# A macaron block on 8 cores: the second feed-forward keeps up times gate as one f32 number, and the order of work is laid out anew

### What does this kernel compute?

```python
x = L0_attn_hidden_states                       # (2, 2048, 256) f32
x = x + 0.5 * ffn(layernorm(x), w1, w2, w3)     # first feed-forward
x = x + mixer(layernorm(x), ...)                # state-space mixer with a convolution
x = x + 0.5 * ffn(layernorm(x), w1, w2, w3)     # second feed-forward

def ffn(x, w1, w2, w3):                         # w1, w2: (704, 256), w3: (256, 704)
    return bitlinear(sigmoid(bitlinear(x, w1)) * bitlinear(x, w2), w3)
def bitlinear(x, w):
    return matmul(x, quantize(w).T)             # weights become -1, 0 or 1
def quantize(w):
    return clip(round(w / (mean(abs(w)) + 1e-8)), -1, 1)
```

### Which lines change?

In passes 4 and 5 `hid` is written as f32 straight into `hfull`, which has room for all six chunks, and the down product reads it there with an f32 copy of w3, `w3f`. The copy is made once, by ScalarE (`w3wide`, 128x1536). The steps `hhi` (high part) and `hlo` (low part) of these two passes are gone. Passes 0 to 3 compute what they did. The lists of all four compute engines are permuted.

```diff
+        w3f = sb("w3f", [P, CH, HID])
...
-        hsplit.append(split_pair(dead_c.bitcast(F16), CH, half))
+        hfull = dead_c[:, 0:CH * half].rearrange("p (m n) -> p m n", m=CH)
...
         def pe_down(pe, f, m):
-            pe.wait_ge(hlo_ready, CH * f + m + 1)
+            if f < SPLIT:
+                pe.wait_ge(hlo_ready, CH * f + m + 1)
+            else:
+                pe.wait_ge(hid_ready, CH * f + m + 1)
...
                 elif f == SPLIT:
+                    pe.wait_ge(w3f_r, 1)
                     pe.wait_ge(t1_r, TILES)
...
+                if f >= SPLIT:
+                    ins = nc.tensor.matmul(dst, hfull[0:n, m, at:at + P], w3f[0:n, m, :],
+                                           start=(m == 0 and t % 2 == 0), stop=(m == CH - 1), skip_group_check=True)
+                    continue
                 for j in range(2):
-                    ins = nc.tensor.matmul(dst, hsplit[f // SPLIT][j][0:n, m, at:at + P], w3T[0:n, m, :],
+                    ins = nc.tensor.matmul(dst, hsplit[0][j][0:n, m, at:at + P], w3T[0:n, m, :],
...
         def dve_hid(dve, f, m):
             dve.wait_ge(sig_ready, CH * f + m + 1)
-            if CH * f + m >= 2:
-                dve.wait_ge(hlo_ready, CH * f + m - 1)
+            if f < SPLIT:
+                if CH * f + m >= 2:
+                    dve.wait_ge(hlo_ready, CH * f + m - 1)
+            elif f > SPLIT:
+                dve.wait_ge(down_done, CH * (f - 1) + m + 1)
...
-            dst, factor = hid[f // SPLIT][m % 2][0:n, 0:w], sig[f // SPLIT][m % 2][0:n, 0:w]
+            dst = hid[0][m % 2][0:n, 0:w] if f < SPLIT else hfull[0:n, m, :]
...
+            def act_widen_w3(act):
+                act.wait_ge(wq_r, 3)
+                nc.scalar.activation(w3f[:], w3T[:], ACT.Copy).then_inc(w3f_r, 1)
```

Of the order, the head and the tail (VectorE's head, TensorE's tail; before, then after):

```diff
-        stats.F.0 thr.0 aggr.F.0 var.F.0 quant.0 thr.1 quant.1 stats.F.1 aggr.F.1 var.F.1 xlo.0.1 xlo.0.0 thr.2
-        quant.2 stats.F.2 aggr.F.2 var.F.2 stats.F.3 hid.0.0 hid.0.1 hid.0.2 winorm aggr.F.3 var.F.3 hid.0.3
...
+        stats.F.0 aggr.F.0 var.F.0 thr.0 quant.0 stats.F.1 aggr.F.1 var.F.1 thr.1 xlo.0.0 quant.1 xlo.0.1 thr.2
+        stats.F.2 aggr.F.2 var.F.2 hid.0.0 quant.2 hid.0.1 winorm hid.0.2 stats.F.3 hid.0.3 hid.0.4 hid.0.5
...
-        T.4.0 T.4.1 turn.3 up.4.0 up.4.1 out.3 up.4.2 up.4.3 down.4.0 down.4.1 up.4.4 down.4.2 up.4.5
-        T.5.0 T.5.1 down.4.3 down.4.4 up.5.0 up.5.1 down.4.5 up.5.2 up.5.3 down.5.0 up.5.4 up.5.5
-        down.5.1 down.5.2 down.5.3 down.5.4 down.5.5
+        T.4.0 T.4.1 turn.3 up.4.0 up.4.1 out.3 up.4.2 down.4.0 up.4.3 down.4.1 up.4.4 up.4.5 down.4.2 down.4.3
+        T.5.0 T.5.1 down.4.4 down.4.5 up.5.0 up.5.1 up.5.2 down.5.0 up.5.3 up.5.4 down.5.1 up.5.5 down.5.2
+        down.5.3 down.5.4 down.5.5
```

### Where does the old version spend its time?

The page is one execution under the profiler, slowest core; times in us unless marked ns, Lnnn a source line. Parts: engine busy times, 40 slices in busy tenths (PEclk is TensorE's granted clock), DMA queues, the critical chain, the costliest instruction groups (busy, mean ns, idle before and its releaser), DMA issues.

```text
span 258.1 us, 6135 instructions; the slowest of 8 cores (245.8 to 258.1 us)
## 1 busy us (share of the span) xinstructions
PE 210.7 (82%) x1889; PEld 130.7 (51%) x1889; DVE 188.4 (73%) x440; ACT 176.4 (68%) x339; POOL 157.1 (61%) x172
## 2 busy tenths in 40 slices
PE   0467899899999878687779596879997986989693
PEld 0343466365555555364374243555544656678471
DVE  0399646945899956899889999489679687675423
ACT  0466899999947736873787368899799482634541
POOL 4026687899898968863670427056996893042542
PEclk9999999999999968997999888899998996899998
DMA  5995400000000000000000000000000000000002
GB/s 128 261 351 160 75 5 0 0 3 0 3 3 0 0 3 1 1 4 0 0 4 0 0 1 0 4 0 3 1 3 3 4 0 5 3 3 3 0 0 85
DMA packets 9312, 7.20 MB, mean 28 GB/s; under 512 B 4736, under 2 KB 8512, under 8 KB 9280
## 3 DMA queue, kind: packets, MB, share of 16 engines
q1 hardware_dynamic: 9280, 6.81, 9.7%
HBM read 6.28 MB, written 0.52 MB: 26 GB/s over the span
## 4 chain that ended last, share of the span: by engine, by line
PE 49%; issue 16%; DVE 16%; ACT 11%; DMA 4%; POOL 3%; DVEq 1%; ACTq 0%; SPq 0%; POOLq 0%
PE bank L492 14%; PE bank L514 7%; PE bank L638 6%; DMA x<-x_in 4%; PE bank L684 3%; PE bank L1099 3%; PE bank L1077 2%; DVE xc_light L897 2%; DVE dt_s L829 2%; PE bank L620 2%; DVE statsF L422 2%; PE bank L972 2%; PE bank L1040 2%; ACT shared L983 2%; ACT xn_mixer L459 1%
## 5 line engine op out<-in xcount | busy, mean ns | idle before, releaser
L492 PE MATMUL bank<-shared,w12T 128*128 128x512 f16 x176 | 44.2, 399 | 3.0 <-DVE shared L577 1.6
L638 PE MATMUL bank<-xnT,wi 128*128 128x512 f16 x150 | 36.6, 389 | 2.6 <-DVE seam L870 2.2
L897 DVE SCALAR_TENSOR_TENSOR xc_light<-bank,cw,xc_light 128x509 f32<-128x509 f32 (+2 forms) x45 | 33.4, 742 | 0.1
L592 POOL TENSOR_TENSOR shared<-shared 128x512 f16<-128x512 f32 (+1 forms) x24 | 29.8, 1245 | 3.2 <-ACT shared L586 3.0
L810 POOL TENSOR_TENSOR xc_light<-xc_light,g 128x512 f32<-128x512 f32 x15 | 19.0, 1270 | 18.4 <-ACT g L804 18.4
L492 PEld LDWEIGHTS bank<-shared,w12T 128*128 128x128 f16 x176 | 17.3, 102 | 23.5 <-issue 8.3
L577 DVE SCALAR_TENSOR_TENSOR shared<-bank,shared 128x512 f32<-128x512 f32 (+1 forms) x24 | 16.4, 684 | 13.9 <-ACT shared L568 8.5
L514 PE MATMUL bank<-w3T,shared 128*128 128x256 f16 (+1 forms) x192 | 24.6, 278 | 0.0
L638 PEld LDWEIGHTS bank<-xnT,wi 128*128 128x128 f16 x150 | 14.4, 100 | 19.3 <-issue 5.9
L514 PEld LDWEIGHTS bank<-w3T,shared 128*128 128x128 f16 (+1 forms) x192 | 18.7, 99 | 6.2 <-issue 1.0
L1121 ACT ACTIVATE XB<-xdt 32x128 f32<-32x128 f32 x64 | 19.6, 307 | 1.7 <-PE bank L1077 1.0
(11 more groups left out here) (191 smaller groups left out, 514.0 us busy)
## 6 DMA issues: line engine op xcount, KB each, us to landing
x<-x_in SPq DMA_DIRECT2D x4, 512.0 KB, 11.9
xc<-W_in_in SPq DMA_DIRECT2D x1, 1344.0 KB, 14.1
M<-w1T_in SPq DMA_DIRECT2D x1, 704.0 KB, 6.2
dec<-w2T_in SPq DMA_DIRECT2D x1, 704.0 KB, 10.4
xu<-w3T_in SPq DMA_DIRECT2D x1, 640.0 KB, 11.4
wo<-W_out_in SPq DMA_DIRECT2D x1, 512.0 KB, 6.4
out<-x SPq DMA_DIRECT2D x2, 256.0 KB, 2.2
xu<-w3T_in SPq DMA_DIRECT2D x1, 64.0 KB, 11.2
```

Source lines behind the costliest of these rows:

```text
L492: ins = nc.tensor.matmul(dst[0:n, :], w12T[:, k, col:col + n], xsplit[f][j][:, k, 0:pass_tokens(f)], start=(k == 0 and j == 0), stop=(k == ...
L592: nc.gpsimd.tensor_tensor(low, src, high, ALU.subtract).then_inc(hlo_ready, 1)
L638: ins = nc.tensor.matmul(dst[:], wi16[jw][:, k, col:col + P], xnT[:, jx, k, :], start=(i == 0), stop=(i == len(PRODUCTS) - 1))
L897: ins = nc.vector.scalar_tensor_tensor(out=dst[:, shift:], in0=src[:, 0:UNIT - shift], scalar=cw[:, n, tap:tap + 1], in1=dst[:, shift:], o ...
```

### How fast was the old version?

| | |
|---|---|
| time, median of 3 runs | 257.86 us (255.34 to 258.67) |
| profiled execution, its own time | 259.78 us |
| its span, on the slowest of 8 cores | 258.1 us |
| spans of the 8 cores | 245.8 to 258.1 us |
| busy share: PE, DVE, ACT, POOL | 82%, 73%, 68%, 61% |
| chain that ended last: PE, issue, DVE, ACT | 49%, 16%, 16%, 11% |

### What did the forecast say?

It priced TensorE's work and waits in the second feed-forward, plus one spot in the head: 257.9 + 1.8 (end) - 1.0 (head) = 258.7 us. It then predicted 258.5 us, range 254.0 to 262.5.

### Did it help?

New time over old: 0.968, so faster.

| | before | after |
|---|---|---|
| time, median of 4 runs each | 257.31 us (255.34 to 258.67) | 249.22 us (248.51 to 258.87) |
| ratio, with its 95% interval | 1 | 0.968 (0.961 to 0.975) |
| profiled execution, its own time | 259.78 us | 249.53 us |
| its span, slowest core | 258.1 us | 248.0 us |
| spans of its 8 cores, and their median | 245.8 to 258.1, 250.2 us | 242.5 to 248.0, 245.1 us |

A forecast was written before the change was run, and what follows sets the result against it.

The forecast's parts named there:

- this side: Whole kernel: faster by over 2%, chance 0.09; within 2% had 0.80, slower by over 2% had 0.11.
- For the other permutations I take zero: Order changes other than the head's first sigmoid product: no effect on the time, 0 us, with a wide error.
- 1.8 us more at the end: Second feed-forward, last 26 us: longer f32 products on TensorE, partly offset by idle time and shorter waits, add 1.8 us.
- 0.98 was taken from other f32 products of the same shape: Second feed-forward, TensorE: one chunk as two f32 products takes 0.98 us, against 0.52 us as four in f16.
- part of the longer work falls into the wait before the second half's transposes: Second feed-forward, TensorE: about 2 us of the added 5.5 us fills idle time before the second half's transposes.
- 1.0 us off: Head: VectorE makes the first sigmoid product ahead of the fourth statistics, not 1.08 us after its sigmoid; 1.0 us less.
- The widening of w3 on ScalarE has slack: ScalarE's one copy of w3 to f32: claimed to have slack; no time was added for it.
- a known cost of 5.5 us on one side: Second feed-forward, TensorE: twelve f32 chunks cost 12 x 0.46 = 5.5 us more; unhidden, with no head gain, 263.4 us.

### Why was the prediction wrong?

The change made the kernel 3.2% faster (257.3 to 249.2 us, ratio 0.968, interval 0.961 to 0.975), where 258.5 us and no difference were forecast, with a chance of 0.09 for this side. **The main cause is the new order of the four engines' work, not the f32 number.** With the new order and the old f16 split the kernel took 247.9 us (0.975, interval 0.963 to 0.986); with the f32 number in the old order it took 256.0 us (1.003, interval 0.999 to 1.006). On the median one of the 8 cores, over all executions compared, the order takes off 5.3 us, and the f32 number adds 0.9 us in the old order and 1.0 in the new; that makes the measured 4.3 us (249.7 to 245.4). Another 1.3 us is the slowest core's distance to the median one, which fell from 3.2 to 1.9 us. That adds to 5.6 us; on the chip of the first comparison the times differ by 8.1 us, and which part of the other 2.5 is that chip's is open.

Point by point:

- **"For the other permutations I take zero" is the step that failed.** The prediction priced the order at one spot of the head, and left the 200 us between the head and the tail at nothing, with a wide error and without a reason. Both halves of the order count: used in the mixer's tiles alone (from its first output product to its last), the new order took 3.3 us off the median core (252.2 us in time, though that ratio, 0.990, is not clear of 1); used ahead of the tiles alone it took 1.6 us off (252.1 us in time, 0.988, interval 0.981 to 0.994).
- In the tiles it is one place. Before, VectorE made a mask product of 3.06 us ahead of two decay products that TensorE waited for, and TensorE stood idle for 0.79, 1.21 and 1.26 us in a stretch of 10 us. The change makes the decay products first, and the waits there sum to 0.53 us. In the changed kernel with one TensorE step put back, the wait of 0.79 us returned and the tiles stayed at 21.4 us. With VectorE's steps put back as well, the other two waits returned, the kernel took 252.8 us, and the tiles took 24.2 us on the core that kept the full clock and 26.0 in the median. The trace of before held this: the waits are rows of it, with the 1.21 us put down to VectorE's decay product, and the diff has the two steps in the other order.
- Ahead of the tiles no single step was isolated, and much of the gain came by TensorE's clock. From the third residual addition of the first feed-forward to the mixer's first output product the old order took 110.8 us, 8.2 us of it at the lower granted clock (1.2 of 2.4 GHz; medians of 32 cores of four kernels), the new one 106.7 us with 3.4 us at the lower clock (40 cores of five kernels). Between cores with the same time at the lower clock 1.5 us of these 4.1 us are left, and the other 2.6 us go with the clock. TensorE's idle time in this stretch fell from 19.3 to 17.4 us between before and after. The stage just ahead of it, from the second residual to the third, lost 2.0 us. Which steps of the order shorten the waits and keep the clock up is open.
- The tail, "1.8 us more at the end", was right against the kernel before: from the first up product to the last residual addition the stage takes 25.4 us instead of 23.7. A chunk costs 0.95 to 1.03 us where 0.98 was taken from other f32 products of the same shape. What was right, too, is that part of the longer work falls into the wait before the second half's transposes. Against the kernel with the new order and the f16 split it is only 0.7 us: there the stage took 24.7 us, with 3.4 us at the lower clock on seven of eight cores, and with the f32 products no core fell to it.
- The head, "1.0 us off", was about right in size: the stage up to the second residual took 72.6 to 74.0 us in the six kernels that have the new order there, and 74.0 to 74.6 in the four with the old. VectorE's first product follows its sigmoid by 0.57 us in the median core instead of 1.07 and starts 0.9 us earlier. The cores of one kernel differ by up to 4.5 us in this stage, so the size is not sharp.
- "The widening of w3 on ScalarE has slack" held in the new order: the stage from the second to the third residual, in which the copy is made, takes 19.8 us with it and, where the f16 split is kept, without it. Ahead of the same cast in the old order, the copy of 1.47 us made the kernel 260.4 us (1.022), by 5.2 us on the median core slower than a later place of the same copy (256.0 us in time): it shifted ScalarE's and GpSimd's work so that on every core a VectorE step of 0.58 us was held up by a row of GpSimd steps, and took 4.26 us.

TensorE is the largest part of the chain that ended last, 49% before and after, so a gain without less work had to come out of its waits or its clock; a list of TensorE's waits by stage, beside the diff of the order, would have shown the tiles. The range reached 4.5 us below the forecast and 4.0 us above it, for a known cost of 5.5 us on one side and an unknown gain on the other, and the measured time lies 4.8 us below its lower end. The granted clock is no rival to the order as the cause, as kernels that differ in nothing but the order differ in it; but it is one of the two ways in which the order acts.

### What carries over to other kernels?

When a diff permutes the lists of all engines, price it by the waits of the busiest engine in each stage and look in the permuted lists for the step that each wait names; "zero" needs as much support as a gain. Put ahead what the busiest engine waits for, and a long step that it needs only later behind it: one such swap, two products of 0.7 us ahead of one of 3 us, was worth some 3 us of its stage. Read the granted clock by stages as well, for an order can gain by it: here 2.6 of 4.1 us in one stretch. A step added to an engine with slack can still cost several times its length, if it shifts the steps of two other engines against each other, so try more than one place for it.

### What did the runs show of the hardware?

**A VectorE step waited for several GpSimd steps in a row.** In before this happened on core 2 alone, to the step that took 0.58 us on the seven other cores; that core's timeline:

```profile
85.56 3.06 DVE L842 TENSOR_SCALAR dt_e<-dt_e 128x256 f32<-128x256 f32 x1
...
86.09 1.16 POOL L592 TENSOR_TENSOR shared<-shared 128x512 f16<-128x512 f32 x1
...
87.20 1.27 POOL L810 TENSOR_TENSOR xc_light<-xc_light,g 128x512 f32<-128x512 f32 x1
...
88.43 1.21 POOL L770 TENSOR_TENSOR xnT<-t,xnT 128x512 f16<-128x512 f32 x1
```

The step misses the places where one GpSimd step follows another at 86.09 and 87.20 and gets through at 88.43 (85.56 + 3.06 = 88.62). After, another step is held in the same way on every core; core 1:

```profile
84.67 3.39 DVE L859 SCALAR_TENSOR_TENSOR dts<-dt_q,dt_s 128x256 f32<-128x256 f32 x1
...
85.40 1.26 POOL L835 TENSOR_TENSOR xc_light<-xc_light,g 128x512 f32<-128x512 f32 x1
...
86.62 1.15 POOL L617 TENSOR_TENSOR shared<-shared 128x512 f16<-128x512 f32 x1
```

It ends 0.29 us after the GpSimd row does (86.62 + 1.15 = 87.77 against 84.67 + 3.39 = 88.06); in before the same step took 0.64 to 0.75 us. The stage from the second to the third residual takes 19.8 us on all cores with it, against 17.8 on most of before and 21.3 on the one that was held. The Trainium skill, "SBUF — State Buffer", section "Who interferes with whom", says that the two engines share a pair of ports under an exclusive lock: where a VectorE instruction is in a mode that uses two ports, or has two inputs in SBUF against a GpSimd instruction that reads SBUF, the one that issues later is blocked for the whole instruction of the other. The trace agrees that the step is blocked, and shows it missing two or three changes from one GpSimd instruction to the next (3.06 to 4.28 us), where by that rule it would be let through at the first. Why it gets through at once on some cores and not on others is open.

**TensorE's gap within its own products.** The gap behind the first 69 of 128 small products, 1.26 us of idle time on core 5, came with the old VectorE order and went with the new one, while TensorE's list was the same in the two kernels that differ in VectorE's order alone. With 1.19 to 1.81 us it stands on all 48 cores of the six profiled kernels that have the old order in the tiles, and on none of the 32 cores of the four with the new. A transfer of 16 KB on the instruction queue is near: in before it ran beside the products (from 208.4 us, for 0.91 us), and in the two kernels that differ in VectorE's order alone it began 0.04 to 0.69 us after the first product on the cores of the one that has the gap, and 2.2 to 2.3 us ahead of it on those of the one that has none. That TensorE ran out of instructions is argued from this and not shown. The Trainium skill, "Runtime: NRT & Kernel Launch", section "Instruction fetch mechanics", calls the cost of going from one block of 16 KiB to the next mostly hidden; if this gap is such a fetch, it was not hidden here.

**The place of the mask product changes its length.** The same product of VectorE, 128x2048 in f32, took 3.06 and 2.93 us ahead of the decay products and 2.33 us behind them, beside the same row of three GpSimd products. The start of the third of them, in before and then after, on core 5:

```profile
203.69 3.12 POOL L1247 TENSOR_TENSOR xu<-xdt,dec 128x512 f32<-128x512 f32 x1
...
198.04 3.13 POOL L1272 TENSOR_TENSOR xu<-xdt,dec 128x512 f32<-128x512 f32 x1
```

The mask product ends 2.2 us after these starts (202.82 + 3.06 = 205.88 and 197.91 + 2.33 = 200.24), and so it does with both steps undone (200.42 to 202.61). So its length is 2.2 us and the time to the next change from one GpSimd product to another; beside no GpSimd product it took 2.29 us. Here VectorE was let through at the first change, and the third GpSimd product took 3.12 us instead of the 1.07 to 1.08 of the two ahead of it.
